# Mean and inverse-deviation rows read by VectorE from PSUM, and the order of scales and low parts in a step

### What does this kernel compute?

```python
# x (2, 1024, 2048), ctx (2, 2048, 2048), weight (2048, 2048), centroids (64, 2048)
q1 = fake_quant(layernorm(x), x1_scale, x1_zp)       # 8 bits
q2 = fake_quant(ctx, x2_scale, x2_zp)
y  = x + q1 @ q2
n  = layernorm(y)
dots = softmax(n @ centroids.T / 0.1) ; hits = dots > 0.01
query_sel, cluster_sel = any(hits, axis=1), any(hits, axis=0)
row_sel = cluster_sel[assignments]
out = y + where(query_sel[:, None] & row_sel[None, :], n @ weight.T + bias, 0)
```

### What was edited?

VectorE reads the mean rows of both batches, and the inverse deviation rows of batch 0, from PSUM banks 4 and 5, in two operations of 128x512 where one of 128x1024 read MR. The inverse rows of batch 0 are no longer copied by ScalarE. The order in a scale step becomes scale, scale, low, low, evict, evict; before it was scale, low of the tile before, scale, low, evict, evict, with one low left for after the loop. The mean of batch 1 waits until batch 0 is scaled, since it takes the banks.

```diff
             std_rows(0)
             next_ctx(NT // 2 + 2, 0)
-            inverse_rows(0)
...
             def centre(b, j, s):
                 v = XY[:, j, b * MB:(b + 1) * MB]
-                dve.tensor_tensor(v, v, MR, ALU.subtract).then_inc(xc_ready, 1)
+                for h in range(GB):
+                    vh = v[:, h * G:(h + 1) * G]
+                    last = dve.tensor_tensor(vh, vh, ps[4 + h][:, :], ALU.subtract)
+                last.then_inc(xc_ready, 1)
...
                 wait(dve, lo_ready, b * NT + j + 1 - slots)
+                if b == 0:
+                    for h in range(GB):
+                        last = dve.scalar_tensor_tensor(out=XN[s][:, h * G:(h + 1) * G], in0=XY[:, j, h * G:(h + 1) * G],
+                                                        scalar=XN_SCALE * D, in1=ps[4 + h][:, :], op0=ALU.mult, op1=ALU.mult)
+                    last.then_inc(xn_ready, 1)
+                    return
...
-            def half1(i, j, part, sums):
+            def centred_pairs(i):
                 for p in range(2):
                     n = 2 * i + p
                     for s in range(2):
-                        part(2 * j + p, s)
+                        centre(0, 2 * n + s, s)
                     add_attention(1, n, p)
-                    if sums:
-                        add_sum(1, n)
-
-            def centre_part(jj, s):
-                centre(0, 2 * jj + s, s)
-
-            def scale_part(jj, s):
-                j = 2 * jj + s
-                scale_rows(0, j, s)
-                if isinstance(j, int) and j == 0:
-                    return
-                low(0, j - 1, 1 - s)
-
-            half1(0, 0, centre_part, True)
+                    add_sum(1, n)
+
+            def scaled_pairs(i, j):
+
+                for p in range(2):
+                    for s in range(2):
+                        scale_rows(0, 2 * (2 * j + p) + s, s)
+                    for s in range(2):
+                        low(0, 2 * (2 * j + p) + s, s)
+                    add_attention(1, 2 * i + p, p)
+
+            centred_pairs(0)
             with dve.Fori(1, NT // 4) as i:
-                half1(i, i, centre_part, True)
+                centred_pairs(i)
             inverse_std(0)
 
-            half1(NT // 4, 0, scale_part, False)
+            dve.wait_ge(rb_ready, GB)
+            scaled_pairs(NT // 4, 0)
             with dve.Fori(1, NT // 4) as i:
-                half1(NT // 4 + i, i, scale_part, False)
-            low(0, NT - 1, 1)
+                scaled_pairs(NT // 4 + i, i)
...
             def mean(b):
 
                 pe.wait_ge(acc_ready, NT * (b + 1))
+                if b == 1:
+                    pe.wait_ge(xn_ready, NT)
```

More of the change, by code:

```diff
@@ L820, in scale_rows @@
                 wait(dve, lo_ready, b * NT + j + 1 - slots)
+                if b == 0:
[4 more added lines that the diff above has]
+                    return
                 if isinstance(j, int) and j == 0:
-                    dve.wait_ge(rrow_ready, GB * (b + 1))
+                    dve.wait_ge(rrow_ready, GB)
                 dve.scalar_tensor_tensor(out=XN[s], in0=XY[:, j, b * MB:(b + 1) * MB], scalar=XN_SCALE * D, in1=MR,
@@ L1363, in query_rows0 @@
                 if r == 0:
-                    pe.wait_ge(rrow_ready, 2 * GB)
+                    pe.wait_ge(rrow_ready, GB)
                 else:
```

### What does the profiler show before the change?

The page is one execution under the profiler, slowest core; times in us unless marked ns, Lnnn a source line. Parts: engine busy times, 40 slices in busy tenths (PEclk is TensorE's granted clock), DMA queues, the critical chain, the costliest instruction groups (busy, mean ns, idle before and its releaser), DMA issues.

```text
span 1031.2 us, 13614 instructions
## 1 busy us (share of the span) xinstructions
PE 947.8 (92%) x4938; PEld 444.2 (43%) x4938; DVE 651.1 (63%) x950; ACT 314.7 (31%) x316; POOL 176.3 (17%) x99
## 2 busy tenths in 40 slices
PE   0689999988879869979999999999999999999998
PEld 0244444433345336434444444444444444444443
DVE  7797676996998989598634434525344355353323
ACT  3556667776734334222110110101101101011000
POOL 0024334662334658000000000000000000000000
PEclk9999999999998969989999999999999999999999
DMA  8868766555521100212210111102101111020000
GB/s 308 304 246 304 287 226 217 190 184 183 183 82 42 41 0 2 83 51 92 82 62 31 61 42 50 66 26 71 61 31 61 38 54 61 31 71 20 31 21 31
DMA packets 32499, 103.80 MB, mean 101 GB/s; under 512 B 5584, under 2 KB 5584, under 8 KB 30288
## 3 DMA queue, kind: packets, MB, share of 16 engines
q1 hardware_dynamic: 32336, 103.32, 28.5%
q0 software_dynamic: 128, 0.02, 0.1%
HBM read 86.53 MB, written 16.79 MB: 100 GB/s over the span
## 4 chain that ended last, share of the span: by engine, by line
PE 73%; DVE 17%; issue 5%; ACT 2%; DVEq 1%; POOL 1%; DMA 1%; SPq 0%; ACTq 0%; POOLq 0%
PE ps L1335 19%; PE ps L1337 19%; PE ps L1336 19%; PE ps L1191 14%; DVE XY L828 4%; DVE XY L782 4%; DVE RX L823 2%; DVE bnst L716 1%; DVE XY L764 1%; DVE RX L792 1%; DVE R L980 1%; DVE wst L973 1%; PE ps L1222 1%; POOL acc L414 1%; DMA XY<-in_x 1%
## 5 line engine op out<-in xcount | busy, mean ns | idle before, releaser
L1335 PE MATMUL ps<-XY,R 128*128 128x512 f16 x1024 | 389.7, 381 | 9.4 <-DVE R L980 7.2
L1336 PE MATMUL ps<-XY,R 128*128 128x512 f16 x1024 | 389.6, 380 | 0.0
L1337 PE MATMUL ps<-XY,R 128*128 128x512 f16 x1024 | 389.6, 380 | 0.0
L1125 DVE TENSOR_TENSOR acc<-acc,RQ 128x512 f32<-128x512 f32 x63 | 43.4, 689 | 243.9 <-ACT acc L659 243.9
L659 ACT ACTIVATE acc<-ps,rsel,osc 128x512 f32<-128x512 f32 x63 | 48.6, 777 | 473.7 <-PE ps L1337 439.5
L1335 PEld LDWEIGHTS ps<-XY,R 128*128 128x128 f16 x1024 | 100.6, 98 | 129.5 <-issue 11.3
L1337 PEld LDWEIGHTS ps<-XY,R 128*128 128x128 f16 x1024 | 100.5, 98 | 121.8 <-issue 1.8
L1336 PEld LDWEIGHTS ps<-XY,R 128*128 128x128 f16 x1024 | 100.5, 98 | 119.0 <-issue 1.7
L1191 PE MATMUL ps<-R,RQ 128*128 128x512 f16 x512 | 114.7, 383 | 13.5 <-DVE XY L764 7.9
L372 POOL PARTITION_ALL_REDUCE wst<-wst x14 | 7.8, 556 | 498.0 <-DVE wst L973 469.4
L1191 PEld LDWEIGHTS ps<-R,RQ 128*128 128x128 f16 x512 | 49.6, 99 | 78.7 <-DVE XY L764 10.8
(11 more groups left out here) (157 smaller groups left out, 858.2 us busy)
## 6 DMA issues: line engine op xcount, KB each, us to landing
RC<-in_ctx_t SPq DMA_DIRECT2D x64, 512.0 KB, 4.4
XY<-in_x SPq DMA_DIRECT2D x16, 1024.0 KB, 7.6
XY<-in_xT SPq DMA_DIRECT2D x32, 512.0 KB, 5.7
out_t<-RQ SPq DMA_DIRECT2D x64, 256.0 KB, 2.0
RC<-in_w_t SPq DMA_DIRECT2D x8, 1024.0 KB, 4.9
R<-in_w_t SPq DMA_DIRECT2D x8, 1024.0 KB, 5.9
RX<-row_stats SPq DMA_DIRECT2D x1, 2048.0 KB, 7.0
RX<-in_cent_t SPq DMA_DIRECT2D x1, 512.0 KB, 4.5
```

The costliest lines, as they stand in the source:

```text
L1335: pe.matmul(acc, w_hi[s][:, k, :], hi, start=(k == 0), stop=False)
L1336: pe.matmul(acc, w_hi[s][:, k, :], lo, start=False, stop=False)
L1337: return pe.matmul(acc, w_lo[s][:, k, :], hi, start=False, stop=(k == NK - 1))
```

### What were the times without the change?

| quantity | value |
|---|---|
| median of 3 runs | 1032.48 us (1030.99 to 1033.93) |
| profiled execution, its own time | 1033.02 us |
| its span in the profile | 1031.2 us |
| mean granted TensorE clock | 0.982 |
| PE busy | 947.8 us (92%) |
| DVE busy | 651.1 us (63%) |
| ACT busy | 314.7 us (31%) |
| POOL busy | 176.3 us (17%) |

### What did the forecast say?

VectorE was taken to set the pace beside batch 1's attention. 16 us from its steps, 1 to 2 us from the dropped copy and low, and about 1 us from batch 1's centres made 18 us less: 1014.5 us, range 1006 to 1025.

### What happened to the run time?

The edit saved 2.9% of the run time.

The changed kernel takes 1002.45 us (median of 4 runs, 1001.29 to 1004.21) against 1032.51 us: a ratio of 0.9706, 95% interval 0.9689 to 0.9723, or 30 us less.

The account below looks back on a forecast made before the run.

Parts of the forecast that it names:

- What bounds batch 0's stage: Beside batch 1's attention VectorE sets the pace, busy 19.93 of 20 us; steps of 8.5 and 8.7 us fall to 6.9.
- Its gain: Batch 0's centre and scale steps: 16 us, plus 1 to 2 us for the dropped copy and trailing low.
- the dropped copy and the trailing low part: Batch 0: the copy and the one low after the scale steps fall away, together 1 to 2 us.
- the 1.2 us that I gave each: Gain counted per VectorE-bound step of batch 0, over about 13 steps, 16 us, allowing for some remaining waits between engines.
- The order in a scale step: Batch 0's scale steps: GpSimd's sum runs out during 3.0 us of scales, then lows take 1.22, from 2.40; step 6.9 us.
- Batch 1's centres, "about 1 us": Batch 1's centres save where they met GpSimd, cost 0.25 us each elsewhere; VectorE's gain counts near their end: about 1 us.
- my price of 1.5 us a tile: A centre with rows from PSUM is two operations at about the eviction's 0.74 us, and should not meet GpSimd.
- the wait and the clock of 0.57: Near the end of batch 1's centres TensorE waits at a clock of 0.57, so what VectorE gains there counts.
- The ways to slower: PSUM halves still wait for GpSimd, centre 3.7 us, about 1045 us; or ScalarE limits, only half gained. Slower: 0.05.

### Why was the prediction right in direction and wrong in size?

The main cause of the measured gain is that VectorE's operations no longer wait for GpSimd's additions, in both batches: 17.1 us in batch 0's stage and 12.5 in batch 1's. A centre of 128x1024 with both inputs in SBUF took 1.21 us alone and up to 3.38 us when it met one of them; two halves with one input in PSUM took 0.68 us each in every case, and 1.2 us a tile. With GpSimd's additions of batch 1 cut to 64 columns (the other sums left out) and all of VectorE's program as before, the kernel fell from 1033.4 to 1020.3 us (ratio 0.9883), and its 16 centres of batch 1 from 27.1 to 19.6 us, the very number that reading PSUM gives. For batch 1's centres and for the order of batch 0's scale steps runs show this. For batch 0's centres no run separates them, and only the traces do: 2.29 us a centre before, 0.68 a half after.

That this is how the chip behaves is also the rule of the Trainium skill, "SBUF — State Buffer", section "Who interferes with whom": a VectorE instruction with two SBUF inputs contends with a GpSimd instruction that reads SBUF, and one with a single SBUF input outside certain modes does not. The traces agree: 2.2 us held off for the one, 0.68 us throughout for the other.

**What bounds batch 0's stage: right.** I took VectorE for the limit beside the attention, at 8.5 to 8.7 us a step against TensorE's 6.9. After the change TensorE is busy 20.00 us of 20 at 200 to 220 us, and VectorE 16.76.

**Its gain: right in the sum, in part by luck.** I counted 16 us for the steps and 1 to 2 us for the dropped copy and the trailing low part. Measured from the first centre of batch 0 to the first weight maximum: 17.1 us. The parts differ: the centre steps gave 7.9, the way over the variance, where the copy is gone, 2.4, and the scale steps with the trailing low part 6.8, of which that part is 1.1. So the steps gave 13.6 and not 16, and the two dropped operations 3.5 and not 1 to 2; the errors nearly cancel.

The eight scale steps lack 3.9 us of the 1.2 us that I gave each. One wait and the clock behind it are as large: ScalarE waited 4.0 us, until 247 us, for a load of context, the low parts waited 4.4 us behind it, and TensorE 2.9 us for an eviction. Its granted clock was then 0.50 from 256 to 258 us, and 128 matmuls took 29.2 us where the 64 ahead of them had taken 14.0: 2.9 + 1.2 us. It was no accident of one execution: in the three kernels that differ from the changed one in batch 1 alone ScalarE waited 3.7 to 4.3 us for a load at the same place, and in the kernel before it did not wait there. Whether the shorter steps bring this wait about was not tested.

**The order in a scale step: right.** I said that the scales from PSUM would run while GpSimd's sum runs out, so that the low parts come free of it. They fell from 2.40 to 1.23 us. With the old order put back alone the kernel took 1008.4 us, 5 us more; with the new order alone in the kernel before it took 1032.65 us against 1033.4, no difference, because the scale then met GpSimd in the low part's place (2.2 us for 1.2).

**Batch 1's centres, "about 1 us": the term that failed.** It was 12.5 us: the 61.21 us between first centre and first scale became 48.76. With batch 1's centres alone put back to SBUF the kernel took 1015.75 us, 11.6 us above the changed one by the ratios. The mechanism was right, that these centres save where they met GpSimd and that VectorE's gain counts there. But the term was not worked out: even at my price of 1.5 us a tile, sixteen tiles are 24 us against the 27.1 they took, a gain of 3.1 us. Three things were mis-sized:

- The price of a centre from PSUM. I set it at 1.5 us, two of an eviction's 0.74, and so charged 0.25 us to each centre that met nobody. Two halves in a row take 1.2 us, hardly more than one of full length (four tiles in 4.86 us, against 4.62 from SBUF where GpSimd's additions were cut). Almost nothing was to be paid: 16 tiles took 19.6 us, and 27.1 - 19.6 = 7.5 us were gained.
- Other operations of the same chain. VectorE's additions of squares, which the change doesn't touch, fell from 10.4 to 8.3 us as they met GpSimd less: 2.1 us. These two make the 9.6 us by which the variance sums came nearer.
- The clock behind the wait. TensorE waited 10.1 us for the last addition of squares, at 357.6 us its work ran out, and from about 360 us its clock was granted at half, 1.2 of 2.4 GHz. The variance sums then took 3.57 us instead of 1.95, the inverse rows 2.96 instead of 1.98, and nine matmuls between them twice their time. From last addition to first scale that is 11.0 us (367.65 to 378.65) against 8.1. I had named the wait and the clock of 0.57, but priced neither. A kernel with the centres put back and the wait filled by 46 matmuls that the result does not need kept the clock at 1.00 and needed 8.0 us there, once the 1.4 us are taken off by which these matmuls ran past the last addition. The whole kernel took 1013.3 us, against 1015.8 without the filler, with intervals that overlap: the traces show the clock's part, the times by themselves do not.

The sum 9.6 + 2.9 is the 12.5 us of the stage. The trace of the kernel before would have shown most of it: the centres' mean in batch 1 was 1741 ns against 1210 for one alone, on a chain that I had already said was on the path.

**The ways to slower: did not come.** No half from PSUM was held off (at most 0.68 us over 64 of them), and ScalarE, 17.55 of 20 us busy now, is near its limit without being it.

### What carries over to other kernels?

Where VectorE and GpSimd run side by side and a group's mean on VectorE lies far above its shortest instruction, lay the two timelines over each other; an input that already lies in PSUM can be read there, in two halves, at hardly more than the price of one SBUF read, and is not held off. Order and operand place belong together: with rows from SBUF a new order only chose which operation met GpSimd. Price such a change in each stage in which VectorE's chain sets the time, and where TensorE waits behind that chain add what its half clock makes of the work on the path.

### What did the runs show of the hardware that was not expected?

Two operations of 128x512 with one input in PSUM, one behind the other, take hardly longer than one of 128x1024 from SBUF: eight in 4.86 us, or 1.21 us a tile, though each is recorded with 0.68 us, since they overlap by 0.07; four of full length from SBUF took 4.62 us. The Trainium skill, "VectorE: DVE Perf Modes", section on the TRN2 errata, gives (N+151)/0.96 ns for an f32 tensor_tensor, that is 691 and 1224 ns for 512 and 1024 elements, close to the 0.68 and 1.22 us recorded; twice its time for 512 elements would put the pair at 1.38 us, an estimate, and the trace has 1.21, so for operations in a row the measurement decides.

With batch 1's centres read from SBUF again and 40 matmuls of zeros put into TensorE's wait before the variance sums, its clock fell to 0.50 about 2 us after they had ended (8.8 us without a gap, then a wait of 1.45 us). In the changed kernel a wait of 1.1 us at the same place, behind matmuls of real numbers, left it at 1.00. Yet zeros are not needed for such a fall, and the length of a wait does not decide it. With 46 filler matmuls of real numbers in place of the zeros the clock fell to 0.50 at 363 us, behind a wait of 1.99 us that had ended at 361.0. The changed kernel had a wait of 1.98 us at the same place in the program, until 352.4 us, and stayed at 1.00. In batch 0's scale steps both have a wait of 2.30 us: behind it, at 240 to 242 us, the one has 0.50 and the changed kernel 1.00.
